# Attention's second pair of each quad: row maxima subtracted on GpSimd, exponential after the transpose

**Trace summary.** How to read it: one execution, slowest core, us unless ns; L and a number is a source line. 1 busy time by engine, 2 the same in 40 slices (tenths; PEclk the granted TensorE clock), 3 DMA queues, 4 the chain that set the end, 5 groups by cost and what they waited for, 6 DMA issues and landing times. The chain is left out here.

```text
span 512.0 us, 10914 instructions
## 1 busy us (share of the span) xinstructions
PE 439.3 (86%) x3456; PEld 278.7 (54%) x3456; DVE 302.6 (59%) x1200; ACT 222.7 (43%) x590; POOL 120.6 (24%) x366
## 2 busy tenths in 40 slices
PE   3999789999688929988888898887789978999986
PEld 1735446665454517655556566554564544656555
DVE  6282145453335856898989999895819314444433
ACT  6220011111114548898989899895532001111100
POOL 1002022221000363444453544520000202121100
PEclk9999999999988965999999999999969999999989
DMA  8999089999950009705005000000061607999962
GB/s 289 377 386 347 29 301 356 357 346 334 266 120 0 1 15 378 286 0 85 0 0 83 0 1 2 0 1 1 1 220 45 215 6 279 344 341 347 337 213 82
DMA packets 26603, 86.92 MB, mean 170 GB/s; under 512 B 5699, under 2 KB 15556, under 8 KB 22468
## 3 DMA queue, kind: packets, MB, share of 16 engines
q1 hardware_dynamic: 20288, 78.03, 46.5%
q0 software_dynamic: 1536, 5.24, 3.1%
q10 hardware_dynamic: 4740, 3.15, 2.0%
HBM read 81.95 MB, written 4.46 MB: 169 GB/s over the span
## 5 line engine op out<-in xcount | busy, mean ns | idle before, releaser
L1072 PE MATMUL bank<-ident,at_probs 128*128 128x128 f32 x384 | 69.5, 295 | 18.5 <-ACT at_probsT L926 8.3
L428 POOL DMA_INDIRECT ff_xg<-rows,ff_gather_index x32 | 37.1, 1160 | 204.7 <-DVE ff_slot_weight L574 117.8
L741 PE MATMUL bank<-ff_y,ff_select 128*128 128x256 f32 x512 | 76.4, 294 | 0.0
L741 PEld LDWEIGHTS bank<-ff_y,ff_select 128*128 128x128 f32 x512 | 65.9, 193 | 2.9 <-issue 1.7
L1072 PEld LDWEIGHTS bank<-ident,at_probs 128*128 128x128 f32 x384 | 41.8, 146 | 41.5 <-ACT at_probs L937 14.6
L937 ACT ACTIVATE at_probs<-scratch,at_neg_max 128x256 f32<-128x256 f32 x128 | 63.6, 497 | 0.0
L487 ACT ACTIVATE ff_y<-bank,ff_slot_weight 128x256 fp32r<-128x256 f32 x32 | 15.2, 474 | 107.7 <-PE bank L730 107.7
L1002 DVE CUSTOM_DVE_ANT_0 scratch<-bank,spare,at_neg_offset 128x256 f32<-128x256 f32 x128 | 61.4, 479 | 0.0
L935 ACT ACTIVATE at_probs<-scratch,at_neg_max 128x128 f32<-128x128 f32 x128 | 50.4, 394 | 17.7 <-DVE at_neg_max L1002 16.4
L597 DVE TENSOR_TENSOR ff_h<-bank,ff_gsilu 128x176 f32<-128x176 f32 x32 | 10.9, 341 | 78.8 <-ACT ff_gsilu L479 78.8
L1000 DVE CUSTOM_DVE_ANT_0 scratch<-bank,spare,at_neg_offset 128x128 f32<-128x128 f32 x128 | 44.5, 348 | 13.7 <-issue 11.3
(11 more groups left out here) (132 smaller groups left out, 683.8 us busy)
## 6 DMA issues: line engine op xcount, KB each, us to landing
w_gu<-in_w_gu SPq DMA_DIRECT2D x24, 1408.0 KB, 14.2
w_lo<-in_w_lo SPq DMA_DIRECT2D x24, 512.0 KB, 15.3
spare<-in_w_gu SPq DMA_DIRECT2D x4, 1408.0 KB, 15.2
scratch<-in_w_gu SPq DMA_DIRECT2D x4, 1408.0 KB, 11.5
w_hi<-in_w_hi SPq DMA_DIRECT2D x24, 192.0 KB, 16.9
spare<-bias_rows_dram SPq DMA_DIRECT2D x32, 128.0 KB, 7.1
spare<-in_w_lo SPq DMA_DIRECT2D x4, 512.0 KB, 16.4
rows<-xn ACTq DMA_DIRECT2D x2, 1024.0 KB, 18.5
```

The source lines that it names most:

```text
L428: pool.indirect_dma_start(out=xg[:, n % AHEAD, :], out_offset=None, in_=w.rows, in_offset=bass.IndirectOffsetOnAxis(ap=gather_index[:, n:n ...
L741: ins = pe.matmul(sums(t), select[:, n % 2, t * P:t * P + P], y[:, n % 2, part, :], start=False, stop=(n == NC - 1), skip_group_check=True)
L1072: ins = pe.transpose(probs_banks[a][:, j * P:j * P + P], probs[:, (2 * p + a) % 8, j * P:j * P + P], m.ident[:, :])
```

**Old kernel.**

| | busy us | share of the 512.0 us span |
|---|---|---|
| TensorE matmuls | 439.3 | 86% |
| VectorE | 302.6 | 59% |
| ScalarE | 222.7 | 43% |
| GpSimd | 120.6 | 24% |

**Task.**

```
scores = einsum('bhid,bhjd->bhij', q, k) * scale + bias      # bias in a causal band of 128
scores = where(causal, scores, -inf)
m      = maximum(max(scores, -1), off)
p      = exp(scores - m)
denom  = sum(p, -1) + exp(off - m)
out    = einsum('bhij,bhjd->bhid', p, v) / denom
```

**Modification.** For the second pair of each quad (p odd) VectorE writes the negated sums straight into `probs`; GpSimd subtracts the negated row maxima in place, in two instructions per head; TensorE transposes the differences; and one ScalarE instruction takes the exponential of both heads out of two PSUM banks into `probsT` (128x768). The two SBUF exponentials per head, VectorE's copy and ScalarE's copy of that pair go away. The first pair of each quad is computed as before. GpSimd's order per quad becomes heads, values (two behind), subtraction (three behind), store (four behind).

```diff
@@ (one semaphore more, "shifted", and a view of two banks) @@
+        both_probs_banks = m.psum[:, 4 * 512:6 * 512].rearrange("p (a n) -> p a n", a=2)
@@ -847,6 +848,15 @@
                 wait_count(pool, pv_psum, o * 8 + (j - 1))
                 src = v[:, j // 2 * 2:j // 2 * 2 + 2, bass.ds(o * 8 + j % 2 * 4, 4), :]
                 pool.tensor_copy(v_quad[:, j % 2, :, :, 0:HD + 1], src).then_inc(v_staged, 1)
+
+            def shift_scores(o, j):
+                quad = o * 2 * B + j
+                for k in (4 * (j % 2) + 2, 4 * (j % 2) + 3):
+                    pool.wait_ge(scored, quad * 8 + 4 + 2 * (k % 2) + 2)
+                    for tile, cols in enumerate((slice(0, P), slice(P, P + S))):
+                        ins = pool.tensor_scalar(probs[:, k, cols], probs[:, k, cols], neg_max[:, k, tile:tile + 1], None,
+                                                 ALU.subtract)
+                    ins.then_inc(shifted, 1)
 
             def store(o, j):
                 pool.wait_ge(quad_out, o * 8 + (j + 1))
@@ -870,14 +880,15 @@
                     if o == 0 and j == 1:
                         values_padded()
                     behind(stage_values, o, j, 2)
+                    behind(shift_scores, o, j, 3)
                     behind(store, o, j, 4)
 
             for o in range(NH // 8):
                 octet(o)
-            for j in (6, 7):
-                stage_values(NH // 8 - 1, j)
-            for j in range(4, 8):
-                store(NH // 8 - 1, j)
+            for j in range(2 * B, 2 * B + 4):
+                for step, lag in ((stage_values, 2), (shift_scores, 3), (store, 4)):
+                    if j - lag < 2 * B:
+                        step(NH // 8 - 1, j - lag)
 
         def by_pairs(eng, pair):
 
@@ -923,19 +934,24 @@
 
                 wait_count(act, pv_psum, i * 2 + (p // 2 - 1))
                 act.wait_ge(pT_psum, i * 8 + (2 * p + 2))
-                act.copy(probsT[:, (2 * p + 1) % 8, :], probs_banks[1][:, 0:P + S]).then_inc(pT_act, 1)
+                if p % 2 == 0:
+                    act.copy(probsT[:, (2 * p + 1) % 8, :], probs_banks[1][:, 0:P + S]).then_inc(pT_act, 1)
+                else:
+                    act.activation(probsT[:, 2 * p % 8:2 * p % 8 + 2, :], both_probs_banks[:, :, 0:P + S], ACT.Exp,
+                                   scale=-1.0).then_inc(pT_act, 1)
 
             def pair(i, p, o):
                 n = i * 4 + p
                 if p == 0 or p == 2 and not last_round(i):
                     take_qkT(i * 2 + (p // 2 + 1), 1 - p // 2)
-                wait_count(act, pT_psum, n * 2 - 6)
-                for k in (2 * p, 2 * p + 1):
-                    act.wait_ge(scored, i * 16 + (2 * k + 2))
-                    act.activation(probs[:, k, 0:P], neg_scores[:, k % 4, 0:P], ACT.Exp,
-                                   bias=neg_max[:, k, 0:1], scale=-1.0).then_inc(exp_done, 1)
-                    act.activation(probs[:, k, P:P + S], neg_scores[:, k % 4, P:P + S], ACT.Exp,
-                                   bias=neg_max[:, k, 1:2], scale=-1.0).then_inc(exp_done, 1)
+                if p % 2 == 0:
+                    wait_count(act, pT_psum, n * 2 - 6)
+                    for k in (2 * p, 2 * p + 1):
+                        act.wait_ge(scored, i * 16 + (2 * k + 2))
+                        act.activation(probs[:, k, 0:P], neg_scores[:, p + k % 2, 0:P], ACT.Exp,
+                                       bias=neg_max[:, k, 0:1], scale=-1.0).then_inc(exp_done, 1)
+                        act.activation(probs[:, k, P:P + S], neg_scores[:, p + k % 2, P:P + S], ACT.Exp,
+                                       bias=neg_max[:, k, 1:2], scale=-1.0).then_inc(exp_done, 1)
                 if exists(n - 2):
                     take_probsT(i, p - 2)
                 if p % 2 == 0:
@@ -987,19 +1003,20 @@
 
             def pair(i, p, o):
                 n = i * 4 + p
-                due, free = n + 1, n * 4 - 4
+                due, free = n + 1, (i * 8 + (2 * p - 4) if p % 2 == 0 else n * 2 - 6)
                 if not isinstance(i, int):
                     due, free = vec.to_reg(due), vec.to_reg(free)
                 vec.wait_ge(bias_loaded[o % 2], 16 * (P // COPIES) * (o // 2 + 1))
                 vec.wait_ge(s_psum, due)
-                wait_count(vec, exp_done, free)
+                wait_count(vec, exp_done if p % 2 == 0 else pT_psum, free)
 
                 for k in (2 * p, 2 * p + 1):
                     scores, tiles = score_banks[k % 4], bias[:, o % 2, k, :]
                     off = neg_offset[:, 8 * o + k:8 * o + k + 1]
-                    vec.tensor_tensor_reduce(neg_scores[:, k % 4, 0:P], scores[:, 0:P], tiles[:, P:2 * P], -1.0,
+                    to = neg_scores[:, p + k % 2, :] if p % 2 == 0 else probs[:, k, :]
+                    vec.tensor_tensor_reduce(to[:, 0:P], scores[:, 0:P], tiles[:, P:2 * P], -1.0,
                                              off, ALU.add, ALU.min, neg_max[:, k, 0:1]).then_inc(scored, 1)
-                    vec.tensor_tensor_reduce(neg_scores[:, k % 4, P:P + S], scores[:, P:P + S], tiles, -1.0,
+                    vec.tensor_tensor_reduce(to[:, P:P + S], scores[:, P:P + S], tiles, -1.0,
                                              off, ALU.add, ALU.min, neg_max[:, k, 1:2]).then_inc(scored, 1)
                 if p % 2 == 1:
                     q2 = p // 2
@@ -1010,7 +1027,7 @@
                                       neg_offset[:, 8 * o + 4 * q2:8 * o + 4 * q2 + 4].unsqueeze(1)
                                       .to_broadcast([P, 2, 4]),
                                       ALU.subtract).then_inc(off_in, 1)
-                if exists(n - 2):
+                if p % 2 == 0 and exists(n - 2):
                     take_probsT(i, p - 2)
                 if p % 2 == 1 and exists(i * 2 + (p // 2 - 2)):
                     finish_quad(i * 2 + (p // 2 - 2), p // 2)
@@ -1019,7 +1036,6 @@
             vec.wait_ge(neg_off_ready, 1)
             by_pairs(vec, pair)
             take_probsT(NQUAD // 2, -2)
-            take_probsT(NQUAD // 2, -1)
             finish_quad(NQUAD - 2, 0)
             finish_quad(NQUAD - 1, 1)
             for half in range(2):
@@ -1066,8 +1082,15 @@
 
             def turn_probs(i, p):
                 for a in range(2):
-                    pe.wait_ge(exp_done, i * 16 + (4 * p + 2 * a + 2))
-                    wait_count(pe, (pT_vec, pT_act)[a], i * 4 + p)
+                    if p % 2 == 0:
+                        pe.wait_ge(exp_done, i * 8 + (2 * p + 2 * a + 2))
+                        wait_count(pe, pT_act, i * 4 + p)
+                    else:
+                        pe.wait_ge(shifted, i * 4 + (p + a))
+                        if a == 0:
+                            pe.wait_ge(pT_vec, i * 2 + (p // 2 + 1))
+                        else:
+                            pe.wait_ge(pT_act, i * 4 + p)
                     for j in range(3):
                         ins = pe.transpose(probs_banks[a][:, j * P:j * P + P],
                                            probs[:, (2 * p + a) % 8, j * P:j * P + P], m.ident[:, :])
@@ -1076,7 +1099,7 @@
             def weigh_values(quad, q2):
 
                 pe.wait_ge(v_staged, quad + 1)
-                pe.wait_ge(pT_vec, quad * 2 + 2)
+                pe.wait_ge(pT_vec, quad + 1)
                 pe.wait_ge(pT_act, quad * 2 + 2)
                 wait_count(pe, outT_ready, quad)
                 wait_count(pe, quad_out, quad)
```

More of the change, by code:

```diff
@@ L803, in attention @@
          ones_ready, cos_done, sin_done, qk_ready, v_ready, high_ready, staged, v_staged, qkT_psum, qkT_ready,
-         s_psum, scored, exp_done, pT_psum, pT_vec, pT_act, pv_psum, outT_ready, turned_psum, off_in, off_ready,
+         s_psum, scored, shifted, exp_done, pT_psum, pT_vec, pT_act, pv_psum, outT_ready, turned_psum, off_in, off_ready,
          den_ready, rden_ready,
@@ L808, in attention @@
              "ones_ready cos_done sin_done qk_ready v_ready high_ready staged v_staged qkT_psum qkT_ready "
-             "s_psum scored exp_done pT_psum pT_vec pT_act pv_psum outT_ready turned_psum off_in off_ready "
+             "s_psum scored shifted exp_done pT_psum pT_vec pT_act pv_psum outT_ready turned_psum off_in off_ready "
              "den_ready rden_ready "
```

**After the run.** The changed kernel takes 629.0 us (median of four runs, 623.95 to 630.62) against 512.07 us for the kernel before beside it: ratio 1.23, 95% interval 1.218 to 1.242. That is 117 us more, about 3.7 us for each of the 32 quads.

What follows compares the result with a forecast made beforehand. The prediction took a once-per-quad loop through GpSimd, TensorE and VectorE as the bound: 3.95 us plus 1.3 us of subtractions, taken as 5.3 against 5.07 us, 7 us more over 32 quads, giving 519 us, range 507 to 532.

Steps and rivals of the forecast that it cites:

- The loop: Attention, once per quad: GpSimd store, staging, subtraction, TensorE's turning, VectorE's finish; 3.95 us without subtractions, 5.2 to 5.7 us with them.
- the term for the subtraction: Four GpSimd subtractions per quad, of 128 and 256 columns: about 0.29 and 0.40 us, 1.3 us overlapped, up to 1.75.
- the prediction's own sum: Attention: 3.95 us plus subtractions, taken as 5.3 us per quad against 5.07; 0.23 x 32 = 7 us more.
- TensorE's way back over weighing the values: TensorE's other path back in attention, about as long as the loop at 5.1 us per quad, adding little.
- What the change saved: Per attention quad, ScalarE about 1 us less, VectorE one 0.55 us copy less; both near 4.2 us, no longer setting the pace.

**Why the prediction was wrong.**

The direction was right and the size was not: 519 us was forecast, in a range of 507 to 532, and 629.0 was measured.

**The main cause.** On GpSimd, subtracting the row maxima of two heads takes 3.0 us per quad (603 ns for 128 columns, 924 ns for 256), in series in a loop of GpSimd, TensorE and VectorE, one turn of which is one quad. With 32 columns per subtraction, 1.36 us in all, and everything else as in the change, the kernel took 520.96 us against 512.07 us before the change. The waiting in that loop then lowered TensorE's granted clock (a mean of 0.57 from 230 to 330 us, most of it at the lower level of 0.50, which is 1.2 GHz; 1.00 is 2.4 GHz), which lengthened the loop again. With ten transposes per quad that nothing reads put into TensorE's waits, the granted clock stayed at 1.00 and the kernel took 570.73 us. So of the 117 us, 59 are the loop at full clock and 58 are the clock.

**The loop was the right thing to look at.** The prediction said that GpSimd's store, its staging, the subtraction, TensorE's turning and VectorE's finish would follow one another once per quad, and that all but the subtraction takes 3.95 us. Measured at full clock: 6.95 us from store to store less 3.00 us of subtraction, 3.95 us. With the short subtraction it was 5.31 less 1.36, again 3.95. Putting the subtraction ahead of the staging, the same work in another order, opened the loop: 5.29 to 5.56 us a quad where the clock was full, 537.87 us in all. (The 5.07 us that the prediction compared its loop with was one quad; the average before was 4.97, which is worth some 3 us of its sum.)

**The step that failed: the term for the subtraction.** The prediction put 1.3 us, at most 1.75, where 3.0 was measured. With 3.0 us in its place the prediction's own sum gives 3.95 + 3.0 = 6.95 us per quad and 572 us for the kernel, which is what was measured with the clock kept up (6.93 and 570.73 us). The prediction took its price from GpSimd's fills, 204 and 312 ns for 128 and 256 columns, or 0.84 ns per column, and from one selection that reads and writes 128 columns in 288 ns. The subtraction took 364, 603 and 924 ns for 32, 128 and 256 columns, 2.5 ns per column on top of some 285 ns. That it reads its columns does not by itself explain this, since the selection does so too; the cause of the price stays open. The trace before held better neighbours, in the same list of GpSimd's groups:

```profile
L152 POOL TENSOR_TENSOR scratch<-scratch 128x64 f32<-128x64 f32 x128 | 37.1, 322 | 2.6
L849 POOL COPY at_v_quad<-at_v 128x72 f32<-128x72 f32 x32 | 8.1, 253 | 12.2 <-PE bank L1085 12.2
L853 POOL COPY xn<-at_heads_out 128x64 f32<-128x64 f32 x32 | 7.6, 236 | 81.4 <-DVE at_heads_out L983 81.4
```

L152 is a subtraction too, of one tile from another: 322 ns for 64 columns, more than the 290 ns assumed for 128. The copies of 64 and 72 columns took 236 and 253 ns, 2.1 ns per column, a slope from only eight columns of two different copies. As an estimate by that slope, 128 and 256 columns take 0.37 and 0.64 us, some 2.0 us for the four; still short, but the loop would have come out at 5.95 us and the kernel near 540, without the clock.

The Trainium skill, page "GPSIMD Engine Reference", section "Elementwise — side-by-side cycle accounting", gives 1.03 cycles per element for bodies of at most two operations and 1.8 for a tight loop, at 1.2 GHz, and 2.6 measured for an addition of two tensors. An estimate from the first two is 0.9 to 1.5 ns per column, from the third 2.2; the subtraction here, of one tensor, shows 2.5 ns in these traces, and the measurement decides.

**A term that was missing: TensorE's clock.** The prediction valued every TensorE step at its duration before, where attention ran at 1.00 nearly throughout. In the changed kernel TensorE waits, ahead of each of the two heads of a quad, 1.8 and 0.9 us even at full clock; four such quads in a row, from 387.55 us on, took 6.92 to 6.98 us each at a granted clock of 1.00 (391 to 411 us, TensorE busy 12.58 of the 20), and then the clock was down again. With the short subtraction and with the added transposes TensorE was busy 79 of 100 us and the clock stayed at 1.00. What exactly brings the clock down is not worked out: with the subtraction ahead of the staging TensorE was busy 82 of 100 us, and in some quads it fell all the same. At the lower clock three transposes took 0.90 us instead of 0.55 and the multiplication by the values 1.51 instead of 0.86. The Trainium skill, page "TensorE: Matmul & The Clock Gate", section "What's actually happening", has the idle array at 1.2 GHz and the warm one at 2.4; the two levels here, 0.50 from 310 to 320 us and 1.00 from 391 to 411 us, agree.

**A path that was waved off.** The prediction called TensorE's way back over weighing the values about as long as the loop and of little weight. At full clock that held: GpSimd's value copy did not wait. At the lower clock this path closes the loop: GpSimd waits 1.62 us for the multiplication by the values before it may stage the next values and subtract, and from store to store it is 3.82 + 0.21 + 3.00 + 2.15 = 9.18 us.

**What the change saved was worth nothing.** ScalarE fell from 222.7 to 197.5 us busy and VectorE from 302.6 to 292.5, as forecast in kind; neither set the pace afterwards. ScalarE's combined exponential (810 ns) waited 107 us for TensorE.

**What to carry to other kernels.**

Price a moved operation by one of the same kind on the same engine: neither a fill nor a selection gave the price of a subtraction, and two sizes of it, for the cost per column, are worth more than one mean. Before work goes to an idle engine, follow that engine's program order around the other engines: what stands in series per turn counts, not its busy share (46% here), and the order of independent steps on it can be worth nearly as much as making the step short (91 us against 108 here). A loop that makes TensorE wait also has to be summed once with TensorE's steps at the lower clock.

**What the runs showed of the hardware that was not expected.**

- A GpSimd tensor-scalar operation from SBUF to SBUF in float32 takes 364, 603 and 924 ns for 32, 128 and 256 columns. With a constant operand in place of a column of scalars it takes 529 and 848 ns for 128 and 256 columns, 75 ns less whatever the width.
- VectorE's work beside it made no difference that shows: near the end of attention, from 459.08 us on, four subtractions ran with only one VectorE copy beside them and took 2.98 us, against 2.98 to 3.00 us in the middle of the stage.
- Ten more transposes per quad on TensorE made the kernel 58 us faster (629.0 to 570.73 us), as the granted clock stayed at 1.00.
